# A one-layer decoder on one core: products of zeros on TensorE, relu and epsilon on ScalarE, more weighing on GpSimd, and new orders

**Profiler page.** How to read it: one execution, slowest core, us unless ns; L and a number is a source line. 1 busy time by engine, 2 the same in 40 slices (tenths; PEclk the granted TensorE clock), 3 DMA queues, 4 the chain that set the end, 5 groups by cost and what they waited for, 6 DMA issues and landing times.

```text
span 238.7 us, 3180 instructions
## 1 busy us (share of the span) xinstructions
PE 153.4 (64%) x804; PEld 115.0 (48%) x804; DVE 207.0 (87%) x436; ACT 155.1 (65%) x332; POOL 151.4 (63%) x166
## 2 busy tenths in 40 slices
PE   0169780987735857776495566575966776756554
PEld 0136470865724556674394545453944453533141
DVE  2297999989899899999999999999999998983841
ACT  2155889883798866857796677486357796843240
POOL 3410497498868498979888987697417354550732
PEclk9999998599795555958679997786797999995667
DMA  6992822753633445645463324310000000100003
GB/s 166 308 357 86 221 93 76 188 138 100 194 93 93 137 122 136 131 105 141 105 162 113 131 50 138 86 39 1 4 0 0 0 0 3 45 0 0 0 0 132
DMA packets 15105, 23.25 MB, mean 97 GB/s; under 512 B 1136, under 2 KB 6640, under 8 KB 15088
## 3 DMA queue, kind: packets, MB, share of 16 engines
q1 hardware_dynamic: 13792, 21.92, 33.2%
q10 hardware_dynamic: 1296, 1.15, 1.4%
HBM read 21.88 MB, written 1.18 MB: 97 GB/s over the span
## 4 chain that ended last, share of the span: by engine, by line
DVE 34%; PE 26%; issue 18%; ACT 13%; POOL 3%; DMA 2%; SPq 1%; DVEq 0%; POOLq 0%; ACTq 0%
DVE hid L1063 9%; DVE prod L1074 6%; PE pY L750 6%; PE pF L244 4%; ACT pD L484 3%; PE pA L244 3%; DVE w L1232 3%; PE pF L882 2%; POOL drive L340 2%; DMA x_sb<-x 2%; DVE am L996 2%; PE pA L714 2%; DVE hid_sb L1063 2%; PE pA L723 2%; DVE tf L1239 2%
## 5 line engine op out<-in xcount | busy, mean ns | idle before, releaser
L340 POOL TENSOR_TENSOR drive<-du,bc 128x512 f32<-128x512 f32 x64 | 79.6, 1272 | 7.9 <-DVE du L1047 2.5
L484 ACT ACTIVATE pD<-delta,negA 128x255 f32<-128x255 f32 x128 | 55.0, 468 | 17.4 <-DVE hid L1063 13.2
L1063 DVE TENSOR_TENSOR_SCAN hid<-pD,drive 128x512 f32<-128x512 f32 x48 | 58.8, 1225 | 2.7 <-ACT pD L484 0.9
L750 PE MATMUL pY<-ident,prod 128*128 128x128 f32 x256 | 45.9, 343 | 17.8 <-POOL prod L378 13.8
L750 PEld LDWEIGHTS pY<-ident,prod 128*128 128x128 f32 x256 | 40.5, 183 | 21.7 <-DVE prod L1074 12.2
L1074 DVE TENSOR_TENSOR prod<-hid,bc 128x512 f32<-128x512 f32 x48 | 32.7, 681 | 0.7 <-PE pY L750 0.3
L378 POOL TENSOR_TENSOR prod<-hid_sb,bc 128x512 f32<-128x512 f32 x16 | 20.3, 1269 | 10.6 <-DVE hid_sb L1063 9.4
L365 POOL TENSOR_TENSOR w<-w 128x352 f32<-128x352 f32 x16 | 16.6, 1041 | 14.1 <-DVE w L1232 13.8
L244 PE MATMUL pF<-ident,w 128*128 128x128 f32 x64 | 12.7, 337 | 11.4 <-ACT w L578 4.5
L1063 DVE TENSOR_TENSOR_SCAN hid_sb<-pD,drive 128x512 f32<-128x512 f32 x16 | 19.2, 1203 | 0.0
L319 POOL TENSOR_SCALAR ve<-mv 128x2 f32<-128x2 f32 x12 | 2.7, 222 | 25.3 <-DVE mv L979 25.3
(11 more groups left out here) (157 smaller groups left out, 347.3 us busy)
## 6 DMA issues: line engine op xcount, KB each, us to landing
bc<-bc_dram SPq DMA_DIRECT2D x32, 512.0 KB, 4.8
w<-w_gate_up SPq DMA_DIRECT2D x1, 1408.0 KB, 9.8
x_sb<-x SPq DMA_DIRECT2D x4, 256.0 KB, 3.8
fs_t<-w_in_t SPq DMA_DIRECT2D x1, 1024.0 KB, 12.4
out<-x_sb ACTq DMA_DIRECT2D x8, 128.0 KB, 1.8
w<-w_down SPq DMA_DIRECT2D x1, 704.0 KB, 11.1
ctx_t<-w_out_t SPq DMA_DIRECT2D x1, 512.0 KB, 12.1
xproj<-xproj_t SPq DMA_DIRECT2D x1, 160.0 KB, 3.0
```

The source lines that it names most:

```text
L340: pool.tensor_tensor(drive[:, s % 2, h], du[:, b, h].unsqueeze(1).to_broadcast([P, SPS, T]), bc[:, g % 4, 0].rearrange("p (n t) -> p n t", ...
L484: act.activation(decay[:, h, n, 1:T], delta[:, b, h, 1:T], ACT.Exp, scale=negA[:, h, k:k + 1]).then_inc(S["decay_ready"], 1)
L750: ins = pe.matmul(pY[:, j, h * P:(h + 1) * P], prod[:, s % 2, h, n, j * P:(j + 1) * P], ident[:], start=(s + n + h + j == 0), stop=False, ...
L1063: dve.tensor_tensor_scan(hid_sb[:, k % 2] if pooled(s, h) else hid, decay[:, h].rearrange("p n t -> p (n t)"), drive[:, s % 2, h].rearrang ...
```

**Starting point.**

| what | value |
|---|---|
| median of 3 runs | 239.72 us (239.43 to 240.22) |
| the profiled execution | 240.53 us, of which 238.7 us are its span |
| VectorE busy | 207.0 us, 87% of the span |
| ScalarE busy | 155.1 us, 65% |
| TensorE busy | 153.4 us, 64% |
| GpSimd busy | 151.4 us, 63% |
| mean granted clock of TensorE | 0.828 |

**Reference program.**

```python
def _layernorm(x, axis=-1, eps=1e-05):
    ...
# 1: selective scan (4 taps, 16 states, rank 128)
u = conv(xt, conv_w) + conv_b                      # causal, per channel
x_dbl = einsum('bld,ed->ble', u, xproj_w)          # dt (128), Bm (16), Cm (16)
delta = softplus(einsum('blr,dr->bld', dt, dtproj_w) + dtproj_b)
deltaA = exp(delta[..., None] * -exp(A_log))
deltaBu = delta[..., None] * Bm[:, :, None, :] * u[..., None]
h = dA * h + dBu                                   # over the 256 tokens
y = einsum('bdn,bn->bd', h, c) + u * D_skip
# 2: one expert per batch, two quantized linears with a smoothing scale
h = _smooth_quant_linear(xe, gate_up_weight); a = silu(gate) * up
out = _smooth_quant_linear(a, down_weight)
# 3: feed-forward of width 704, inputs and weights rounded to 255 steps
hq = _ste(silu(gate) * up); out = einsum('bsi,oi->bso', hq, w2q)
```

**Patch.**

**Products of zeros.** GpSimd clears a bfloat16 tile `zero` of 128 by 128. `filler(k, i)` on TensorE issues two products of it, 512 columns each, into pY. There are 70 calls: 12 ahead of the first scan's sums (k = 0), 8 within each of the four batches' sums (k = 1 to 4), where they add zeros to pY, and 26 behind the last residual of the scan (k = 5).

**GpSimd weighs** six of a batch's eight second halves and no longer four, 24 of the 64 half steps and no longer 16.

**Relu and epsilon.** z_pos is made by a Relu with bias on ScalarE, and the adding of epsilon (`var_eps`) is on ScalarE too; GpSimd keeps the power. **x** of batches 1 to 3 has a semaphore for each batch. **The orders** of all four compute engines are written anew.

```diff
         def pooled(s, h):
-            return h == 1 and s % 2 == 1
+            return h == 1 and s % 4 != 3
...
             for b in range(1, NB):
-                sp.dma_start(x_sb[:, b], xr[:, b]).then_inc(ld["x"], 16)
+                sp.dma_start(x_sb[:, b], xr[:, b]).then_inc(ld[f"x{b}"], 16)
...
+                pool.memset(zero[:], 0.0).then_inc(S["zeroed"], 1)
...
             def rsqrt(k, b):
-                pool.wait_ge(S[f"mv{k}"], JT * (b + 1))
-                pool.tensor_scalar(ve[k][:], mv[k][:, :, 1], LN_EPS, None, ALU.add).then_inc(S[f"ve{k}"], 1)
...
-            constants(); rsqrt(0, 0); diagonals(1); rsqrt(0, 1); rsqrt(0, 2); rsqrt(0, 3); drive_step(0, 0, 0)
+            pads(); constants(); diagonals(1); rsqrt(0, 0); rsqrt(0, 1); rsqrt(0, 2); rsqrt(0, 3)
...
+            def prep_relu(b):
+                act.wait_ge(S["pre_mm"], b + 1)
+                if b > 1:
+                    act.wait_ge(S["delta_ready"], b - 1)
+                for h in range(H):
+                    act.activation(z_pos[:, b % 2, h], conv_bank(b)[:, h * T:(h + 1) * T], ACT.Relu, bias=dtb[:, h:h + 1])\
+                       .then_inc(S["z_pos_ready"], 1)
+            def var_eps(k, b):
+                act.wait_ge(S[f"mv{k}"], JT * (b + 1))
+                if b > 0:
+                    act.wait_ge(S[f"rstd{k}"], b)
+                act.activation(ve[k][:], mv[k][:, :, 1], ACT.Copy, bias=LN_EPS).then_inc(S[f"ve{k}"], 1)
...
+            var_eps(0, 0); var_eps(0, 1); prep_out(0); prep_norm(1); var_eps(0, 2); diagonals(0); prep_dt(0)
+            prep_norm(2); prep_out(1); prep_abs(0); prep_relu(0); prep_exp(0); prep_ln(0); var_eps(0, 3)
...
+            def filler(k, i):
+                if k == 0:
+                    pe.wait_ge(S["zeroed"], 1)
+                if k == NB + 1:
+                    pe.wait_ge(S["x1_ready"], NB)
+                for _ in range(2):
+                    pe.matmul(pY[:].rearrange("p j d -> p (j d)"), zero[:], zero[:].unsqueeze(1).to_broadcast([P, 4, P]),
+                              start=k in (0, NB + 1), stop=k in (0, NB + 1), skip_group_check=True)
...
             def prep_stats(b):
-                if b == 0:
-                    dve.wait_ge(ld["x0"], 16)
-                else:
-                    dve.wait_ge(ld["x"], 16 * (NB - 1))
+                dve.wait_ge(ld[f"x{b}"], 16)
                 stats(0, x_sb[:, b], b)
...
-            def prep_relu(b):
-                dve.wait_ge(S["z_abs_ready"], H * (b + 1))
...
```

More of the change, by code:

```diff
@@ L963, in _ @@
-            mm3(3, 1, 1); turn_qf(3, 0); turn_qf(3, 1); mm4(3, 0); mm4(3, 1)
+            def filler(k, i):
[6 more added lines that the diff above has]
+                              start=k in (0, NB + 1), stop=k in (0, NB + 1), skip_group_check=True)
@@ L966, in _ @@
+            mm4(3, 1)
         @block.vector
@@ L1336, in _ @@
-            gate_up3(0, 0, 1); stats3(1); weigh(3, 6, 1); gate_up3(0, 1, 0); scan(3, 7, 0); scan(3, 7, 1)
-            max_w(2); weigh(3, 7, 0); scale_w1(2); max_x(2); inv_w1(2); scale_x1(2); inv_x1(2); open3(0, 0)
-            shift(2, 1); max4(0, 0); residual1(3); max3(1); stats2(3); scale3(1); inv3(1); gate_up1(2); norm2(3)
-            gate1(2); up1(2); scale4(0, 0); amax_a(2); ratio_a(2); gate_up3(0, 1, 1); gate_up3(1, 0, 0)
-            inv4(0, 0); inv_smooth2(2); factor4(0, 0); amax_x(3); ratio_x(3); gate_up3(1, 0, 1); max_ad(2)
@@ L1351, in _ @@
-            open3(3, 1); max4(3, 1); scale4(3, 1); inv4(3, 1); factor4(3, 1); down(3, 0); down(3, 1)
+            zeros(); constants(); prep_stats(0); prep_norm(0); prep_stats(1); shift(0, 1); conv_first()
+            prep_stats(2); shift(0, 2); prep_bc(0); max_w1(0); max_w1(1); max_w1(2); prep_stats(3); max_w1(3)
+            max_w2(0); prep_delta(0); du_first(); max_w2(1); scale_w12(); wmax_in(0); wmax_in(1); prep_bc(1)
+            shift(0, 3); wmax_in(2); wmax_in(3); wmax_ctx(0); scan(0, 0, 0); scan(0, 0, 1); weigh(0, 0, 0)
@@ new lines, in _ @@
+            scan(1, 1, 1); residual1(0); scan(1, 2, 0); stats2(0); weigh(1, 2, 0); prep_delta(2); prep_delta(3)
+            scan(1, 2, 1); scan(1, 3, 0); shift(1, 0); weigh(1, 3, 0); scan(1, 3, 1); weigh(1, 3, 1)
+            scan(1, 4, 0); scan(1, 4, 1); amax_x(0); weigh(1, 4, 0); ratio_x(0); scan(1, 5, 0); scan(1, 5, 1)
+            weigh(1, 5, 0); inv_smooth1(0); scan(1, 6, 0); scan(1, 6, 1); max_x(0); weigh(1, 6, 0); scale_x1(0)
+            max_w(0); inv_x1(0); scan(1, 7, 0); weigh(1, 7, 0); scan(1, 7, 1); scale_w1(0); weigh(1, 7, 1)
@@ new lines, in _ @@
+            scale3(0); ratio_a(1); weigh(3, 3, 1); amax_x(2); inv3(0); ratio_x(2); inv_smooth2(1); scan(3, 4, 0)
+            scan(3, 4, 1); inv_smooth1(2); weigh(3, 4, 0); max_ad(1); scale_ad(1); gate_up3(0, 0, 0); inv_ad(1)
+            scan(3, 5, 0); gate_up3(0, 0, 1); scan(3, 5, 1); max_w(2); weigh(3, 5, 0); expert_out(1)
+            scan(3, 6, 0); max_x(2); scan(3, 6, 1); scale_w1(2); weigh(3, 6, 0); scale_x1(2); stats3(1); inv_x1(2)
+            inv_w1(2); scan(3, 7, 0); shift(2, 1); weigh(3, 7, 0); scan(3, 7, 1); open3(0, 0); weigh(3, 7, 1)
```

255 lines of the change are left out of this document (128 added, 127 removed).

**Forecast.** VectorE was taken to bound the two middle stretches, chains through several engines the start and end. 5.8 + 1.9 + 3.4 = 11.1 us off 240.53 gave 229.4, 228.6 for a median; forecast 229, own range 225 to 233, wider range 223 to 238.5.

**Outcome.** New time over old: 0.969, so faster.

| | before | with the change |
|---|---|---|
| median of 4 runs each, same chip | 239.92 us (239.43 to 240.22) | 232.01 us (231.49 to 232.26) |
| ratio, 95% interval | 1 | 0.969 (0.964 to 0.974) |
| the profiled execution | 240.53 us, span 238.7 | 231.49 us, span 229.7 |
| VectorE, GpSimd busy | 207.0, 151.4 us | 199.1, 158.2 us |
| granted clock, mean | 0.828 | 0.947 |

The change wins 7.9 us (239.92 - 232.01), and 9.0 in the profiled spans, whose executions lie 0.6 us above the one median and 0.5 under the other; the prediction was 229.0, in a range of 223 to 238.5. One remark on the numbers of the experiments: ratios leave out disturbed executions and medians don't, so where the two differ, both are given. A difference of a ratio is turned into us with 239 us.

A forecast was written before the change was run, and what follows sets the result against it.

The forecast's parts named there:

- Term 1: Scans: eight weighs (6.0 us) and relu (2.4 us) leave VectorE, together 8.4 us, bounds 7.0 to 11.6.
- Term 2: Scans: new VectorE idle time from GpSimd's added work, 2.6 us, leaving a stretch of 134.1 us, 5.8 won.
- such waits: Scans: `drive` waiting for `bc`, or long VectorE waits for drives or sums, would show the forecast wrong.
- GpSimd the bound: Rival: GpSimd keeps its waits, the scans last 149.0 us and the kernel takes 243.5 us; chance 0.11.
- the ring of `bc`: Scans: four buffers refilled only when a step is weighed, so late GpSimd weighs hold back loads and drives.
- Term 3: Start: batch 1's statistics no longer wait for all x loads; 1.9 us won, bounds 0.5 lost to 4.3 won.
- Term 4: End: products of zeros hold TensorE's clock and `quant4` comes forward; 3.4 of 3.7 us, bounds nothing and 4.5.
- The 0.64 us of the `mm4`: End: saving at full clock counted on the chain up to the last batch's first gate-up product.
- The 0.69, 0.64 and 0.6 us: End: savings counted for one `turn_qf`, one `mm4` up to the last `down`, and the second half's `quant4` coming forward.
- the rival that the clock isn't held: Zeros fail to hold TensorE's clock, the end's gain goes, and the kernel takes 234.5 us; chance 0.15.
- The forecast had it at 1.00: Sign expected: TensorE's granted clock at 1.00 up to the last transposes, last batch's `mm3` at 0.77 us.

The follow-up runs named there:

- e6: The kernel before with only the products of zeros added, 70 calls, old orders: 1.004 of the kernel before, 239.63 us.
- e11: The kernel before with only 24 of 64 half steps weighed on GpSimd, no zeros, old orders: 1.052 of the kernel before, 251.62 us.
- e7: The changed kernel with eight weighs back on VectorE, 16 of 64 half steps on GpSimd: 1.001 of the kernel before, 238.81 us.
- e1: The changed kernel with all 140 products of zeros left out: 0.998 of the kernel before, 240.67 us.
- e5: The changed kernel without any edit, repeated on another chip: 0.966 of the kernel before, 232.4 us beside 238.7.
- e8: The changed kernel with z_pos (relu) made on VectorE again: 0.974 of the kernel before, 232.60 us.
- e3: The changed kernel without the 12 calls of zeros ahead of the first sum: 0.959 of the kernel before, 230.76 us.
- e10: The changed kernel with the statistics of batches 1 to 3 waiting for all three loads of x again: 0.962 of the kernel before, 232.14 us.
- e2: The changed kernel without the 26 calls of zeros behind the scan's last residual: 0.983 of the kernel before, 236.04 us.
- e4: The changed kernel with four more calls of zeros at the last batch's transposes: 0.953 of the kernel before, 230.42 us.
- e12: The changed kernel with four more calls of zeros at the end and 21 more among the scans: 0.949 of the kernel before, 227.55 us.

**Why the prediction came close, and which of its steps failed.**

The direction and the size are right, and the engine is right. By stretch of the two profiled executions the forecast was 1.9 us won in the start, 5.8 in the scans, nothing behind them and 3.4 in the end; measured were 3.2, 4.3, a loss of 0.7, and 2.2. That the sum comes close is in part luck, as the start's excess covers what the scans lack. And the terms are not what each part is worth by itself. The measured combinations, relu and epsilon going with the new orders:

| orders | weighs on GpSimd | zeros | ratio |
|---|---|---|---|
| old | 16 | no | 1 |
| old | 16 | yes | 1.004 (e6) |
| old | 24 | no | 1.052 (e11) |
| new | 16 | yes | 1.001 (e7) |
| new | 24 | no | 0.998 (e1) |
| new | 24 | yes | 0.966 (e5) |

With the new orders, leaving out the weighs or the zeros costs all of the gain; with the old ones, neither wins anything alone (both together were not tried there, and the weighs at one set of places only). The profiles, one execution each, show where. The stretches lie in a row, as the prediction had them: e7 loses in the scans (143.63 us, 136.23 in e5) and nothing behind them (64.36, e5 65.95); e1 loses little in the scans (136.71) and 7.3 us behind them (73.23). The step that failed is that each saving was counted from the old orders, and that the new orders were given no price. Without one of the parts they are slower than the old ones in that part's stretch. With 16 weighs on GpSimd the scans last 143.63 us in the new orders and 139.91 in the old. Without zeros the clock behind the scans is 0.80 in the new orders and 0.96 in the old, and from the last weigh to the end it takes 73.23 and 68.81 us. So a part is worth more in the new orders than it saves in the old ones: the products of zeros had 3.4 of 11.1 us in the prediction, and leaving them out costs 7.6.

**Term 1, 8.4 us: right in what leaves, wrong in what stays.** The groups give 5.5 us of weighs (32.7 - 27.2) and 2.6 of relu in the scans (six halves), 8.1. VectorE's busy time in the scans fell by 5.5 (134.44 to 128.97). The difference of 2.6 us is work that the new order moves in: 0.9 us from the start (a maximum over the expert's weights and a piece beside it), and most of the rest from behind the last weigh, where VectorE is busy 1.5 us less (53.2 to 51.7). I take it that this shifts the stretches' lengths and not the time; no run shows it. Leaving out the eight weighs costs 6.4 to 8.2 us in e7's lists, the 6.0 of the prediction or more.

ScalarE's Relu took 469 ns, as the 468 of Abs in the earlier trace rows. The time that it gives back is within the spread (e8). The rule of the Trainium skill (ScalarE: Activation LUTs, Rules for kernel authors), relu on VectorE, is neither borne out by e8 nor refuted.

**Term 2, 2.6 us: 1.2.** VectorE idled 5.5 us in the scans and idles 6.7. GpSimd is busy 122.6 us (124 forecast) and idle 13.1 (under 15). The scans last 135.7 us, 134.1 forecast; 4.3 us won, 5.8 forecast. The drives do wait for their rows `bc`, 6.1 us in all where it was 2.0 before: the prediction named such waits as a sign that it is wrong, and VectorE idles only 1.2 us more.

**The rival on the other side, GpSimd the bound, was the right mechanism for another kernel.** It was worked out to 149.0 us of scans, with GpSimd keeping its waits; in the old orders 24 weighs give 151.1 (e11), through the buffers that term 2 named, and more through `prod` than through the ring of `bc`. With the new orders the sums wait 6.8 us for GpSimd's weighs and not 27.2.

**Term 3, 1.9 us: the start is 3.2 us shorter, and the time doesn't follow.** The statistics of batch 1 start at 6.97 us (7.2 forecast). Of the 3.2 us 2.0 are TensorE's rate, of which the term had nothing: the first projection rows take 1.13 us, where rows of that shape took 2.08, and without the zeros the first scan is 2.0 us later (e3). That leaves 1.2 for what the term counted at 1.9. The failed step is that an earlier start ends earlier: neither e3 nor e10 is slower than e5, with intervals of 0.5 to 0.8% to either side. What takes it up stays open.

**Term 4, 3.4 us: 3.1 to 3.9 (e2), made up otherwise.** The four gate-up products and VectorE's scaling alternate, so all four pay and not one: from the first scaling to the last it took 4.0 us and takes 2.7:

```profile
220.84 0.89 DVE L1232 TENSOR_TENSOR w<-pF,ws 128x704 f32<-128x704 f32 x1 [3.27 <-PE pF L882]
...
224.86 0.88 DVE L1232 TENSOR_TENSOR w<-pD,ws 128x704 f32<-128x704 f32 x1
```

```profile
212.81 0.89 DVE L1261 TENSOR_TENSOR w<-pF,ws 128x704 f32<-128x704 f32 x1 [2.46 <-PE pF L902]
...
215.46 0.88 DVE L1261 TENSOR_TENSOR w<-pD,ws 128x704 f32<-128x704 f32 x1
```

The 0.64 us of the `mm4` between the last y and its transposes is hardly on the path: from the one to the other it took 3.18 us (214.49 to 217.67) and takes 2.99 (207.70 to 210.69). The 0.69, 0.64 and 0.6 us for the last half of transposes and products and for `quant4` were not won in the first profile, and half of them in e5's: from the last scaling on it took 13.8 us, and takes 14.2 and 12.9. The 18 products were sized from a row of four gate-up products, at 5.0 us; they take 4.05, do not reach the transposes, and leave a gap of 1.32 us. The second half's transposes behind it ran at half rate in the first profile and at the full rate in six others (e4), so the rival that the clock isn't held came true in one execution, for this place. The forecast had it at 1.00 up to the last transposes; in the scans it was 0.92.

The rule of the Trainium skill (TensorE: Matmul & The Clock Gate, Why this matters for your kernels), no idle gaps between bursts, is what e12 follows in six more gaps, and its trace agrees: 0.99 of the clock in the scans, 0.92 with the change.

**Left open.** Why the zeros are worth 7.6 us together and some 2 as a sum of their parts: e1's profile shows 1.9 us more in the start, 2.0 behind the scans and 5.3 in the end than e5's, but which place holds the clock for which was not tried in pairs. What e4's four calls do. And what the new orders alone are worth, without any of the parts, and the old ones with both; that the new orders cost time by themselves is read from e1 and e7, in one profile each.

**What to carry over.**

Where one engine is full and another's queue stands close behind it, leave one part of a change out at a time and also put each part alone into the old kernel: a part that is worth nothing alone can be worth everything in company, where new orders fit it and are slower than the old ones without it. An engine that takes over work needs its pieces at the right places of its list before it can help: 24 weighs on GpSimd cost 12 us in the old orders (e11), and in the new ones taking eight of them back costs 6 to 8 (e7). Work that nobody needs, set into an engine's idle time, can pay where that engine's clock falls; no run here put it in front of work that was ready, so what it costs there is not shown.

**What the runs showed of the hardware beside that.**

The same products at the start do not bring TensorE to its full rate each time. In e2 and e4 the eight products ahead of the first projection take 3.62 us both, and that projection starts at 12.41 and 12.34 us; its four rows take 2.08 us in e2 and 1.13 in e4. Of nine profiles of kernels with these calls in the new orders, six have the full rate there and three half (e2, e7, e10). From 12 to 20 us the granted clock reads 1.00 in all nine, so it doesn't show this; the row's duration does. And products of zeros raise the clock though their operands are zero: 0.828 without them (e1), 0.947 with 140, 0.974 with 190 (e12), in one execution each.
